# Two ternary chunks move from attention A2 to the expert stage F1, whose nine chunks start at block 4

## The chip, the cores and the metric

One Trainium2 chip, 8 cores. Each core computes two of the sixteen sequences; nothing passes between cores. The time is that of the slowest core, in microseconds (us).

## The reference

Four layers, each an attention (A0 to A3) over a fixed context and then a feed-forward part (F0 to F3), both added to the running `x` (16 x 128 x 256, float32). F0, F1 and F3 are mixtures of experts plus a shared expert, all computed densely here. F2 has ternary weights, which the kernel must derive from float32 weights itself, group of 64 by group of 64:

```
x = x + _L1_ffn_ref(_layernorm(x), ...)            # F1: 32 experts of 128 columns, shared of 256
x = x + _L2_xattn_ref(_layernorm(x), ctx_512, ...) # A2
x = x + _L2_ffn_ref(_layernorm(x), ...)            # F2
def ternary_quant(w_fp32, g=64):
    w_g = w_fp32.astype(bfloat16).reshape(-1, g)
    scale = clip(mean(abs(w_g), axis=-1, keepdims=True), 1e-08, None)
    q = clip(round(w_g / scale), -1, 1)
    return (q * scale).reshape(w.shape)            # value; the gradient does not matter
```

## The kernel before

The five engines run programs written out by hand, tied by semaphores. Each engine takes its instructions strictly in order, so an instruction that waits holds everything behind it. The stages follow each other: A0, F0, A1, F1, A2, F2, A3, F3.

**F1** is a loop of 34 blocks (block `i` is one expert, or half of the shared one). In block `i` TensorE (PE) makes 12 matmuls for gate and up (L1475, L1477; the weights are split in a high part WH and a low part WL), then the down product of block `i-2` (L1516), which waits until VectorE (DVE) has added the down product of block `i-4` to X (semaphore `y`). ScalarE (ACT) makes `SIL` from the gate (L795), and splits the high part WH of the weights eight blocks past its down product, which in block `i` is index `i+19` (L664). GpSimd (POOL) then makes their low part WL (L543) and, in blocks 8, 11, 14 and 17, keys for A2. DVE multiplies `AV = B * SIL` (L1123), and then adds the down product of block `i-3` to X (L1155, two instructions). TensorE's transposes for A2's keys (L1439) stand in blocks 11, 14, 17 and 20, and ACT's copies of them (L787) in blocks 12, 15, 18 and 21.

**The ternary weights** are made in 12 chunks of 128x512. A chunk is loaded into one of two buffers `QA`; ACT makes its absolute value `QU` (step Qa, L718) and sign `QG` (Qg, L721); TensorE sums the groups with one bf16 matmul (L1342); DVE makes the scale `QS` (Qs, L1051), a difference and a comparison (Qd, L1055, L1058), a sum and a product (Qr, L1061, L1064) and the weights `WQ` (Qo, L1068). In F0 and F1 the table `QUANT_AT` says at which block a chunk starts; its steps lie at 0, 1, 1, 2, 3 and 4 blocks past it. F0 makes 3 chunks (0 to 2), A1 none. In A2 `with_quant` puts the steps between the stages of attention, and there L1055 and L1061 run on POOL (L574, L577); the product of the matmul takes one of the two banks B4 and B5 that the transposes of the queries use in turn, in the order of the list `TURNED`. A turn of PE waits until the one two before it has been read.

**The loads** all go through the queue of SyncE (SP), which is also in order. For weight index `idx` it waits until POOL has made the low part of index `idx-4`, and issues the load of WS (L403), then that of WD (L409), and then that of a chunk (L413) if this is its turn. The rule for chunk `c` in F1 is

```
after = F1.w + QUANT_AT[F1][0][before - TQ_F0 - TQ_A1] + 3 + AHEAD + RAW   # before = c - 2
```

with `F1.w` 14, `AHEAD` 5 and `RAW` 4: the load of chunk `c` follows the weight load that POOL's work in block (start of chunk `c-2`) + 3 lets go.

Of the kernel before, what the change touches and what calls it, by code (L numbers as in the profile page):

```python
# [119 lines left out]
SPLIT_IN_A0, SPLIT_IN_WC = 4, 6  # L120
F1_EARLY, F3_EARLY = range(19, 22), range(53, 56)
H_START, H_EVERY = 11, 3
TQ_F0, TQ_A1, TQ_F1 = 3, 0, 7
BEFORE_A2 = TQ_F0 + TQ_A1 + TQ_F1
ORDER = {"A0": with_others(order(2), [("H", i, 0) for i in range(SPLIT_IN_A0)] + [("L", 0, 0)], H_START, H_EVERY),
         "A1": with_others(with_quant(order(4), range(TQ_F0, TQ_F0 + TQ_A1), 4), [("H", i, 0) for i in F1_EARLY], 18, 12),
# [19 lines left out]
F0 = Experts(NB8, 0, 0, 1, 0)  # L146
F1 = Experts(NB32, NB8, NB8, 3, 1)
# [83 lines left out]

QUANT_AT = {F0: (range(3, 3 + 3 * TQ_F0, 3), 0), F1: ((5, 8, 12, 15, 19, 22, 26), TQ_F0 + TQ_A1)}

QUANT_STEPS = (("Qa", 0), ("Qg", 1), ("Qs", 1), ("Qd", 2), ("Qr", 3), ("Qo", 4))

# [1 line left out]
def ge(eng, semaphore, value):  # L239

    if value > 0:
        eng.wait_ge(semaphore, value)


def build(nc, x, ctx, lw, bias_c, bias_r, bias_g, wb, qw, out):
    stack = ExitStack()
    with stack:
# [123 lines left out]
        def quant_stages(f, i):  # L371

            if f not in QUANT_AT:
                return []
            steps, first = QUANT_AT[f]
            return [(stage, first + steps.index(i - late)) for stage, late in QUANT_STEPS if i - late in steps]
# [17 lines left out]
        def _(sp):  # L394
# [26 lines left out]
            for idx in range(RAW, NW):  # L421
# [9 lines left out]
                for c in range(2, N_TQ):  # L431
                    before = c - 2
                    if before < TQ_F0:
                        after = QUANT_AT[F0][0][before] + 3 + AHEAD + RAW
                    elif before < TQ_F0 + TQ_A1:
                        after = F0.n - 1 + AHEAD + RAW
                    elif before < BEFORE_A2:
                        after = F1.w + QUANT_AT[F1][0][before - TQ_F0 - TQ_A1] + 3 + AHEAD + RAW
                    else:
# [826 lines left out]
        def _(pe):  # L1266
# [14 lines left out]
            def keys(name, bank):  # L1281
                j = key_index(name)
                pe.wait_ge(S.kx, j + 1)
                for n in range(UNITS):
                    last = nc.tensor.transpose(bank[:, tokens(n)], KX[:, tokens(n)].bitcast(F32), IDENT[:])
                last.then_inc(S.kt, 1)
# [155 lines left out]
            def experts(name):  # L1442
# [116 lines left out]
                for i in range(f.n + behind):  # L1559
# [15 lines left out]
                    if f is F0 and i == KEYS1_AT:  # L1575
                        ge(pe, S.q_s, sum(1 for j in QUANT_AT[F0][0] if j + 1 < KEYS1_AT))
                        keys("A1", B[5])
# [113 lines left out]
```

## Time and profile before

| | us |
|---|---|
| median of 3 runs | 317.06 (316.56 to 318.42) |
| the profiled execution | 315.59 |
| its span on the slowest core (core 5) | 313.9 (313.1 to 313.9 over the cores) |
| PE busy in the span | 294.1 (94%) |
| DVE, ACT, POOL busy | 203.9, 158.9, 129.6 |
| mean granted clock of TensorE | 0.995 of 2.4 GHz, all cores |

Starts of instructions are us from the start of the span, and every row below is of core 5. F1 runs from about 107 to 192, A2 from about 197 to 220, and F2 from 227. "Busy" sums the durations of instructions, which overlap a little on each engine, so what one costs in a queue is read from the start of it to the start of the next.

### The profile page before, as it was taken

To read this page: it belongs to the slowest core of one execution; us is meant where nothing else is said; L and a number is where in the kernel's file an instruction comes from. 1 tells how busy PE (TensorE), PEld (TensorE's weight loads), DVE (VectorE), ACT (ScalarE), POOL (GpSimd) and SP (SyncE) were. 2 spreads that over 40 slices of the span, in tenths; PEclk is the share of its full clock that TensorE was granted. 3 is DMA by queue.
4 is the path that set the end of the run, shared out by engine and by line. 5 is a ranking of instruction groups with operands and counts; after the bars stand their busy time and mean duration, and the time that the engine had idled before them with its cause. 6 is when DMAs were issued, how large, how long until landed. Compare 5 with 4: busy or idle time off the path is not lost.

```text
span 313.9 us, 6213 instructions; the slowest of 8 cores (313.1 to 313.9 us)
## 1 busy us (share of the span) xinstructions
PE 294.1 (94%) x2102; PEld 242.1 (77%) x2102; DVE 203.9 (65%) x527; ACT 158.9 (51%) x338; POOL 129.6 (41%) x218
## 2 busy tenths in 40 slices
PE   6798989999999999999999998999999999999996
PEld 4656988886555799999999986777798555699994
DVE  4645765798943476989989876564576865444232
ACT  3694553762686534566664433566274477343410
POOL 5094985892130016877756562050102221003600
PEclk9999999999999899999999999999999999999999
DMA  6564362865031006677778883000000031003200
GB/s 149 186 142 146 103 158 67 219 180 133 0 102 33 1 19 163 177 200 198 191 173 212 200 205 82 2 2 0 0 3 1 2 100 36 0 5 99 69 0 33
DMA packets 21038, 29.76 MB, mean 95 GB/s; under 512 B 2832, under 2 KB 11408, under 8 KB 20880
## 3 DMA queue, kind: packets, MB, share of 16 engines
q1 hardware_dynamic: 21008, 29.37, 36.4%
q8 instruction: 17, 0.28, 0.4%
q14 instruction: 13, 0.11, 0.1%
HBM read 29.10 MB, written 0.26 MB: 94 GB/s over the span
## 4 chain that ended last, share of the span: by engine, by line
PE 78%; DVE 8%; ACT 6%; issue 5%; DMA 1%; POOL 1%; SPq 0%; DVEq 0%; ACTq 0%; POOLq 0%
PE B L1475 18%; PE B L1516 9%; PE B L1477 9%; PE B L1518 5%; PE B L1279 5%; PE B L1393 4%; PE B L1376 4%; PE B L1367 4%; PE B L1354 3%; PE B L1428 2%; PE B L1472 2%; DVE QX L1086 2%; PE B L1335 1%; DMA X<-x 1%; PE B L1492 1%
## 5 line engine op out<-in xcount | busy, mean ns | idle before, releaser
L543 POOL TENSOR_TENSOR WL<-WS,WH 128x256 fp32r<-128x256 f32 x124 | 89.1, 743 | 87.2 <-ACT WH L664 86.5
L1475 PE MATMUL B<-XT,WH 128*128 128x256 f32 x496 | 110.6, 303 | 1.3 <-DVE AV L1123 1.3
L1475 PEld LDWEIGHTS B<-XT,WH 128*128 128x128 f32 x496 | 82.8, 191 | 3.3 <-DVE AV L1123 1.5
L795 ACT ACTIVATE SIL<-B 128x256 f32<-128x256 f32 x70 | 27.0, 385 | 76.6 <-PE B L1475 73.1
L1477 PE MATMUL B<-XT,WL 128*128 128x256 f32 x248 | 65.2, 284 | 0.0
L1123 DVE TENSOR_TENSOR AV<-B,SIL 128x256 f32<-128x256 f32 x70 | 29.4, 422 | 34.6 <-PE B L1475 30.0
L1477 PEld LDWEIGHTS B<-XT,WL 128*128 128x128 f32 x248 | 47.6, 192 | 1.1
L1086 DVE TENSOR_REDUCE QX<-B 128x4 fp32r<-128x512 f32 x48 | 31.5, 688 | 15.1 <-PE B L1367 14.4
L664 ACT CAST WH<-WS 128x512 fp32r<-128x512 f32 x62 | 37.7, 617 | 0.0
L1516 PE MATMUL B<-WD,AV 128*128 128x256 f32 x136 | 34.9, 380 | 0.5 <-DVE X L1155 0.5
L747 ACT ACTIVATE EX<-B 128x512 f32<-128x512 f32 x48 | 29.0, 604 | 12.5 <-PE B L1376 8.3
L1279 PE MATMUL B<-KS_A,IDENTR 128*128 128x512 f32 (+1 forms) x124 | 34.6, 397 | 0.0
L479 POOL TENSOR_TENSOR RS<-VE,HALF 128x1 f32<-128x1 f32 x16 | 9.1, 570 | 51.7 <-DVE VE L883 51.7
L1155 DVE SCALAR_TENSOR_TENSOR X<-B,WGT,X 128x256 f32<-128x256 f32 x60 | 26.0, 474 | 0.1
L1516 PEld LDWEIGHTS B<-WD,AV 128*128 128x128 f32 x136 | 23.2, 189 | 3.0 <-DVE AV L1123 0.9
L1279 PEld LDWEIGHTS B<-KS_A,IDENTR 128*128 128x128 f32 x124 | 21.2, 189 | 4.3 <-issue 1.6
L1354 PE MATMUL B<-IDENT,QX 128*128 128x128 f32 x128 | 19.5, 276 | 3.7 <-ACT KS_A L676 1.9
L1518 PE MATMUL B<-WD,AV 128*128 128x256 f32 x88 | 21.9, 379 | 0.0
L1393 PE MATMUL B<-EX,VU_A 128*32 128x128 f32 x384 | 20.4, 285 | 0.7 <-ACT EX L747 0.7
L1354 PEld LDWEIGHTS B<-IDENT,QX 128*128 128x128 f32 x128 | 14.8, 140 | 7.6 <-ACT KS_A L676 2.4
L1376 PE MATMUL B<-QXT,KS_A 128*128 128x512 f32 x40 | 19.7, 492 | 1.0 <-ACT QXT L740 1.0
L1367 PE MATMUL B<-KS_A,QXT 128*128 128x512 f32 (+1 forms) x48 | 16.6, 398 | 1.6 <-ACT QXT L733 0.6
(191 smaller groups left out, 438.2 us busy)
## 6 DMA issues: line engine op xcount, KB each, us to landing
WS<-wb SPq DMA_DIRECT2D x62, 256.0 KB, 3.6
WD<-wb SPq DMA_DIRECT2D x62, 128.0 KB, 3.9
QA<-qw SPq DMA_DIRECT2D x12, 256.0 KB, 4.9
LW<-lw SPq DMA_DIRECT2D x1, 1072.0 KB, 9.8
X<-x SPq DMA_DIRECT2D x2, 128.0 KB, 3.1
out<-X SPq DMA_DIRECT2D x2, 128.0 KB, 2.0
BC<-bias_c SPq DMA_DIRECT2D x1, 128.0 KB, 9.5
CTX<-ctx SPq DMA_DIRECT2D x1, 64.0 KB, 2.2
```

The costliest lines, as they stand in the source:

```text
L543: last = nc.gpsimd.tensor_tensor(WL[:, idx % RING, cols], WS[:, idx % RAW, cols], WH[:, idx % RING, cols].bitcast(F32), ALU.subtract)
L664: nc.scalar.copy(WH[:, idx % RING], WS[:, idx % RAW]).then_inc(S.whi, 1)
L1086: nc.vector.tensor_reduce(maxima, of_step, AX, ALU.max).then_inc(S.mx, 1)
L1123: nc.vector.tensor_tensor(AV[:, n % HELD], B[2 + n % 2][:, 0:T], SIL[:, n % 3], ALU.mult).then_inc(S.mul, 1)
L1279: nc.tensor.matmul(bank[:, 0:of.shape[1]], by, of, start=True, stop=True)
L1354: last = nc.tensor.transpose(bank[:, tokens(j)], QX[:, n, tokens(j)].bitcast(F32), IDENT[:])
L1376: last = nc.tensor.matmul(B[2 + s % 2][:], KS1[a.keys][:, n, tokens(s)], QXT2[:, n % 2], start=True, stop=True)
L1393: last = nc.tensor.matmul(B[6 + n % 2][bass.ts(j, STRIP), tokens(s)], values_of, EX[:, (q0 + s) % 4, tokens(j)], start=True, stop=True, sk ...
L1475: last = nc.tensor.matmul(bank[:, 0:T], WH[:, k, at], x, start=first, stop=final)
L1477: nc.tensor.matmul(bank[:, 0:T], WL[:, k, at], x, start=False, stop=False)
L1516: last = nc.tensor.matmul(B[4 + n % 2][:, bass.ts(t, D)], hidden, WD[:, idx % RING], start=True, stop=True)
L1518: last = nc.tensor.matmul(B[6 + t][:, 0:D], hidden, WD[:, idx % RING], start=i == 0, stop=i == f.n - 1)
```

## The change

F1 makes nine chunks (3 to 11) in place of seven, and A2 none. The blocks at which F1's chunks start become 4, 7, 9, 12, 15, 18, 21, 24, 27; they were 5, 8, 12, 15, 19, 22, 26. The loads follow the same table.

```diff
-TQ_F0, TQ_A1, TQ_F1 = 3, 0, 7
+TQ_F0, TQ_A1, TQ_F1 = 3, 0, 9
 BEFORE_A2 = TQ_F0 + TQ_A1 + TQ_F1
...
-QUANT_AT = {F0: (range(3, 3 + 3 * TQ_F0, 3), 0), F1: ((5, 8, 12, 15, 19, 22, 26), TQ_F0 + TQ_A1)}
+QUANT_AT = {F0: (range(3, 3 + 3 * TQ_F0, 3), 0), F1: ((4, 7, 9, 12, 15, 18, 21, 24, 27), TQ_F0 + TQ_A1)}
```

On ACT in F1, before, from block 8 to block 12 (a row SIL opens a block; the QU is that of chunk 5, in block 12):

```order
120 L795 ACTIVATE SIL<-B 128x256
121 L664 CAST WH<-WS 128x512
122 L718 ACTIVATE QU<-QA 128x512
123 L795 ACTIVATE SIL<-B 128x256
124 L664 CAST WH<-WS 128x512
125 L721 ACTIVATE QG<-QA 128x512
126 L795 ACTIVATE SIL<-B 128x256
127 L664 CAST WH<-WS 128x512
128 L795 ACTIVATE SIL<-B 128x256
129 L664 CAST WH<-WS 128x512
130 L795 ACTIVATE SIL<-B 128x256
131 L664 CAST WH<-WS 128x512
```

On ACT in F1, of the change, from block 8 to block 12:

```order
121 L795 ACTIVATE SIL<-B 128x256
122 L664 CAST WH<-WS 128x512
123 L721 ACTIVATE QG<-QA 128x512
124 L795 ACTIVATE SIL<-B 128x256
125 L664 CAST WH<-WS 128x512
126 L718 ACTIVATE QU<-QA 128x512
127 L795 ACTIVATE SIL<-B 128x256
128 L664 CAST WH<-WS 128x512
129 L721 ACTIVATE QG<-QA 128x512
130 L795 ACTIVATE SIL<-B 128x256
131 L664 CAST WH<-WS 128x512
132 L795 ACTIVATE SIL<-B 128x256
```

The QU of chunk 5 stands in block 9 now (row 126), three blocks sooner than before (where it is behind the last row shown).

On SP's queue in F1, before, from the loads of index 29 on (QA is chunk 5's load):

```order
63 L403 DMA WS<-wb 128x512
64 L409 DMA WD<-wb 128x256
65 L403 DMA WS<-wb 128x512
66 L409 DMA WD<-wb 128x256
67 L403 DMA WS<-wb 128x512
68 L409 DMA WD<-wb 128x256
69 L413 DMA QA<-qw 128x512
```

On SP's queue in F1, of the change, the same stretch and the next load of a chunk:

```order
65 L403 DMA WS<-wb 128x512
66 L409 DMA WD<-wb 128x256
67 L413 DMA QA<-qw 128x512
68 L403 DMA WS<-wb 128x512
69 L409 DMA WD<-wb 128x256
70 L403 DMA WS<-wb 128x512
71 L409 DMA WD<-wb 128x256
72 L403 DMA WS<-wb 128x512
73 L409 DMA WD<-wb 128x256
74 L413 DMA QA<-qw 128x512
```

The load of chunk 5 moved up past one pair of weight loads, from behind index 31 to behind index 30, while its reader moved up three blocks. The load of chunk 6 stands behind index 33.

On PE in A2, one piece of the difference (the first of the two group sums; the transposes that follow it later take banks in turn with it):

```order
 L1363 MATMUL B<-MQ,IDENTR 128x512
 L1367 MATMUL B<-KS,QXT 128x256 x2
-L1342 MATMUL B<-QU,GROUP 128x512
 L1378 MATMUL B<-MK,IDENTR 128x512
 L1380 MATMUL B<-QXT,KS 128x128 x4
```

Only the group sum is gone from PE's queue; the second one goes in the same way.

## Rows read from the trace of the kernel before

**Rows 1.** Waits of PE in F1, 110 to 190: who waited for whom, total, times, longest.

```profile
PE B L1516 <- DVE X L1155: 0.5, 1, 0.5
```

**Rows 2.** The chain that ended last, in F1: start, us, what.

```profile
121.94 0.86 PE B L1516 x4
122.81 0.22 PE B L1342
...
142.16 0.44 PE B L1439 x4
```

**Rows 3.** Timeline of PE in A2: start, us, instruction [idle before <-releaser].

```profile
203.58 0.62 PE L1354 MATMUL B<-IDENT,QX 128*128 128x128 f32 x4
204.81 0.63 PE L1354 MATMUL B<-IDENT,QX 128*128 128x128 f32 x4 [0.61 <-DVE QS L1051]
205.20 0.48 PE L1363 MATMUL B<-MQ,IDENTR 128*128 128x512 f32 x1
```

**Rows 4.** Timeline of ACT in A2.

```profile
204.27 0.58 ACT L733 CAST QXT<-B 128x512 fp32r<-128x512 f32 x1
```

**Rows 5.** Timeline of DVE in A2.

```profile
202.92 0.69 DVE L1086 TENSOR_REDUCE QX<-B 128x4 fp32r<-128x512 f32 x1 [0.45 <-PE B L1367]
```

**Rows 6.** Timeline of ACT in F1: blocks 6, 9, 10, 12 and 13.

```profile
121.27 0.38 ACT L795 ACTIVATE SIL<-B 128x256 f32<-128x256 f32 x1 [0.87 <-PE B L1475]
...
128.34 0.39 ACT L795 ACTIVATE SIL<-B 128x256 f32<-128x256 f32 x1 [0.87 <-PE B L1475]
...
130.83 0.39 ACT L795 ACTIVATE SIL<-B 128x256 f32<-128x256 f32 x1 [1.07 <-PE B L1475]
...
135.84 0.39 ACT L795 ACTIVATE SIL<-B 128x256 f32<-128x256 f32 x1 [1.83 <-PE B L1475]
...
136.63 0.63 ACT L718 ACTIVATE QU<-QA 128x512 bf16<-128x512 f32 x1
137.16 1.16 ACT L787 CAST KS<-B 64x512 fp32r<-64x512 f32 x2
138.35 0.39 ACT L795 ACTIVATE SIL<-B 128x256 f32<-128x256 f32 x1
138.63 0.61 ACT L664 CAST WH<-WS 128x512 fp32r<-128x512 f32 x1
```

**Rows 7.** Timeline of SP's queue in F1: index 30, index 31, chunk 5.

```profile
126.17 0.33 SPq L403 DMA_DIRECT2D WS<-wb  x1
...
128.47 0.33 SPq L403 DMA_DIRECT2D WS<-wb  x1
...
129.32 0.43 SPq L413 DMA_DIRECT2D QA<-qw  x1
```

**Rows 8.** Landing of QA's loads: all twelve, then those at 129.3 and 136.4.

```profile
DMA to landing us min/median/max: 3.4/4.9/5.7
...
DMA to landing us min/median/max: 4.2/4.2/4.2
...
DMA to landing us min/median/max: 5.3/5.3/5.3
```

**Rows 9.** Timeline of POOL in F1: blocks 9 and 10, block 13.

```profile
130.43 3.45 POOL L543 TENSOR_TENSOR WL<-WS,WH 128x256 fp32r<-128x256 f32 x4
...
139.31 1.42 POOL L543 TENSOR_TENSOR WL<-WS,WH 128x256 fp32r<-128x256 f32 x2 [0.99 <-ACT WH L664]
```

**Rows 10.** Timeline of DVE in F1: end of block 8, block 9.

```profile
127.92 0.80 DVE L1061 TENSOR_TENSOR QS<-QU,QD 128x512 bf16<-128x512 bf16 x1
...
129.10 0.42 DVE L1123 TENSOR_TENSOR AV<-B,SIL 128x256 f32<-128x256 f32 x1
...
130.22 0.68 DVE L1051 TENSOR_SCALAR QS<-B 128x512 bf16<-128x512 f32 x1
130.82 0.90 DVE L1068 TENSOR_TENSOR WQ<-QM,QG 128x512 fp32r<-128x512 bf16 x1
```

**Rows 11.** Busy us of each engine in one stretch: PE, PEld, DVE, ACT, POOL, clock, DMA share.

```profile
160.00:170.00 10.00, 10.00 (x73) 9.46 (x72) 9.84 (x22) 5.04 (x11) 6.32 (x10) 1.00 0.79 200
```

## The prediction

> **What bounds the kernel now.** I read the waits of PE first. In F1 they hold a single entry, 0.5 us in 80 [rows 1]: F1 is as long as PE's own instructions, so each instruction that PE gets there is paid in full, and DVE, ACT and POOL cost nothing as long as they are not late. In A2 the timeline of PE shows one wait that a ternary chunk makes: the transpose at 204.81 stood 0.61 us behind DVE's QS [rows 3]. The timelines of ACT, POOL and SP in F1 then show how late each may be.
>
> **A2, what goes.** The transpose at 204.81 (queries of unit 1, second turn) waited for its bank, which the group sum of chunk 10 had held. Without that turn it follows the transpose at 203.58 by what such a transpose takes, 205.20 - 204.81 = 0.39 [rows 3], so at 203.97. Its other condition, the maxima, is met by 202.92 + 0.69 = 203.61 [rows 5]. The next instruction, at 205.20 before, then waits for ACT's QXT, done at 204.27 + 0.58 = 204.85 [rows 4], and starts at 204.89: 0.31 are gained, and ACT's copy is what is late next. Two group sums go, 0.22 each as in F1 [rows 2]; the second is on the path, the first stands ahead of a product that waits for ACT anyway, so I count 0.1 of it. A2 gives 0.31 + 0.22 + 0.1 = 0.6 us. The bounds are 0 (everything was cover) and 0.61 + 0.44 = 1.05. What DVE, ACT and POOL no longer do in A2 hides under PE there.
>
> **F1, what comes on PE.** Two group sums of 0.22 [rows 2]: 0.44 us.
>
> **F1, the loads.** This is the term that decides. Chunk 5 was used at 136.63 and its load issued at 129.32 [rows 6, 7]: 7.3 us, against a landing that takes 3.4 to 5.7 [rows 8]. Now its QU stands in block 9, and its load follows the weight load at 126.17 by what it followed the one at 128.47, 0.85 us [rows 7]: 127.02. Block 9 begins with the SIL at 128.34, and 0.22 later because a group sum has moved from block 9 to block 8; QU comes 0.79 behind a SIL (136.63 - 135.84) [rows 6], so at 129.35. The cover is 2.3 us. No load of a chunk landed in that.
>
> Chunk 5's own load took 4.2 [rows 8]; it lands at 131.22, and ACT waits 1.9 us. Behind the QU stands the SIL of block 10, 0.53 on (137.16 - 136.63), at 131.78 with 0.03 for the signal, against 130.83 [rows 6]. PE forgives this, but behind the SIL stands the split of index 29: 0.28 later, 0.61 long (138.35, 138.63) [rows 6], and POOL starts 0.07 behind it and takes 1.42 [rows 9]: done at 134.16, where POOL was through with that block at 133.88 [rows 9]. SP issues the weight load of index 33 behind that, at 134.19, and the load of chunk 6 0.85 later, at 135.04. That load took 5.3 at 136.4 [rows 8]: it lands at 140.34. ACT reaches the QU of chunk 6 in block 12 at 135.84 + 0.22 + 0.79 = 136.85, and waits 3.5 us.
>
> **What that does to PE.** A block is 2.28 us (130.83 - 128.34 less one group sum) [rows 6, 2]. SIL of block 13 could start at 135.84 + 0.22 + 2.28 = 138.34. The group sum lies 1.54 behind a block's SIL (122.81 - 121.27) [rows 2, 6], so PE is there at 139.88, and QU ends at 140.34 + 0.03 + 0.63 = 141.0: a first stall of 1.1. Behind QU, ACT still copies KS, 1.19 (138.35 - 137.16): the SIL of block 13 starts at 140.37 + 0.53 + 1.19 = 142.09 and DVE's AV at 142.52. DVE needs 1.12 for AV and two additions (130.22 - 129.10) [rows 10] and 0.08 to finish: X holds the down product of block 10 at 143.7. PE wants that in block 14, ahead of the down product of block 12, which starts 1.54 - 0.86 = 0.68 behind the SIL [rows 2]: 138.34 + 2.28 + 0.22 + 0.68 = 141.52. PE is 2.2 us late, the first stall included. With landings a and b of the two loads the stall is a + b - 7.3 us. The shortest give nothing (3.4 twice, 6.8), the longest 4.1.
>
> From block 15 on chunks lie three blocks apart and the loads keep pace: a chunk's load goes out 0.98 behind a SIL (129.32 - 128.34) and its QU stands two blocks, one group sum and 0.79 behind that SIL, a cover of 4.6 us. At the median 4.9 ACT waits 0.3 there, at the longest 1.1. ACT stood idle 0.87 to 1.07 ahead of a SIL [rows 6], and PE takes a late SIL without loss, as above: I count nothing. The two loads that fed A2 were issued in F1 before too, so DMA has no more to do.
>
> **The sum.** 0.44 + 2.2 - 0.6 = +2.0 us on the profiled 315.59. The profile is 1.5 under the median of the runs; against that, 317.06 + 2.0 = 319.1.
>
> **A rule against the row.** All twelve loads of 256 KB landed 3.4 to 5.7 us behind their issue [rows 8], at a DMA share of 0.79 [rows 11]. The Trainium skill (DMA: Bandwidth & Descriptors, Anatomy of one DMA) gives, fitted on loads that GpSimd issued, about 2.0 us plus the bytes at 436 GB/s. By that page, an estimate, such a load takes 2.6, both chunks arrive nearly in time, and the kernel would come out at the first rival's time. The trace doesn't agree here, with 4.9 in the middle.
>
> **Rivals.**
> *The wait is covered.* If the two landings sum to 7.3 or less, or if PE's queue forgives more than I found, only 0.44 - 0.6 = -0.2 remains: 316.9. For it speaks that PE waited for nobody in F1 though ACT and DVE were often late by a few tenths; against it, that the landings must both be near the shortest. 0.22.
> *DVE becomes the bound of F1.* It was busy 9.84 of 10 us where chunks lie three blocks apart [rows 11]. In block 10 of the change, Qs (0.60) and Qr (1.18) fall together: with 1.12 that is 2.9 us in 2.5 [rows 10]; in block 11 Qd and Qo do. By the same rows a round of three blocks costs DVE about 7.0 to 7.4, and PE 3 x 2.28 + 0.22 = 7.06. DVE may be 1.0 late (the addition that PE asks for is that much early). If each of the four last rounds loses 0.3, and the last is not forgiven, another 1 us comes on top: 320.1. Chance 0.14. WQ took 0.90 where its neighbour took 0.68 for as many elements [rows 10]. The Trainium skill (SBUF — State Buffer, Who interferes with whom) says that a DVE instruction with two SBUF inputs and a GpSimd instruction that reads SBUF lock each other out; POOL works in every block of F1, and that page is a reason for this rival.
> *The other side: A2 was paced by its chunks.* If DVE's chunk work delays the maxima as well, so that its removal lets ACT's QXT come earlier, A2 gives its upper bound twice, once for each chunk: 2.1, and with loads that just arrive the sum is 0.44 - 2.1 = -1.7: 315.4. It decides only if DVE was late with maxima, and it stood idle 0.45 us ahead of the one at 202.92 [rows 5]. 0.04.
>
> **Chances and range.** The forecast, a wait for both loads and a stall of 1 to 3 us, has 0.60. What counts is the slowest of eight cores, so long landings weigh more than short ones. 0.5% is 1.6 us, about what a measurement of this kernel can tell. The forecast's own range is 317.9 to 320.2, and about a sixth of it lies within 0.5%. So faster 0.04, same 0.22 + 0.12 + 0.04 = 0.38, slower 0.58 (the DVE case nearly all there). The range 316.9 to 320.4 takes in the covered case and the DVE case.
>
> **What would show it.** ACT idle ahead of the QU of blocks 9 and 12, by about 2 and 3.5 us, ended by the load of QA. PE's waits in F1: L1342 for ACT's QU about 1 us, L1516 for DVE's X about 1 us, both near 140 to 144, and none of size later. In A2 the wait for QS gone, and A2 shorter by 0.6. I am wrong if the loads land within about 3.6 us each, or if PE waits for DVE after block 20, or if A2 gives over 1 us.

## The result and the profile after

| | before | after |
|---|---|---|
| median, us | 316.84 (14 runs) | 320.87 (14 runs) |
| the profiled execution | 315.59 | 318.65 |
| spans of the cores in it | 313.1 to 313.9 | 313.9 to 316.9 |

The change makes the kernel slower by 1.0%: the ratio of the times is 1.0102, 95% interval 1.0083 to 1.0121, which is +3.2 us or 320.1 (1.0102 x 316.84; disturbed runs are left out of the ratio, not of the medians). Forecast were +2.0 us and 319.1, with a range of 316.9 to 320.4. The direction and most of the steps held; the stall of PE was larger than its term, and it came in part by a path that the prediction had ruled out.

The cores, which before lay within 0.8 us of each other, do so no longer. Span and mean granted clock of each core, after:

```profile
core 1: 316.9 us, clock 0.989
...
core 3: 316.9 us, clock 0.995
...
core 5: 313.9 us, clock 0.999
```

Two cores are the slowest, at different clocks, so there are two things to find. I begin with core 1. The waits of PE in F1 (100 to 196), which answer to [rows 1], and under them ACT's waits in the same stage:

```profile
PE B L1516 <- DVE X L1155: 1.4, 3, 0.7
```

```profile
ACT QU L718 <- DMA QA<-qw: 4.0, 2, 2.2
```

Before, PE had one wait for DVE's X, of 0.5. Now there are three, and ACT has two waits for QA's loads that were not there. On SP's queue, core 1 (to set beside [rows 7]), both loads go out where they were expected, at 126.99 and 135.18 (forecast 127.02 and 135.04):

```profile
126.99 0.43 SPq L413 DMA_DIRECT2D QA<-qw  x1
...
135.18 0.43 SPq L413 DMA_DIRECT2D QA<-qw  x1
```

ACT's timeline, core 1, in blocks 9 and 12 (to set beside [rows 6]):

```profile
131.13 0.63 ACT L718 ACTIVATE QU<-QA 128x512 bf16<-128x512 f32 x1 [1.75 <-DMA QA<-qw]
131.67 0.36 ACT L795 ACTIVATE SIL<-B 128x256 f32<-128x256 f32 x1
...
139.13 0.63 ACT L718 ACTIVATE QU<-QA 128x512 bf16<-128x512 f32 x1 [2.23 <-DMA QA<-qw]
139.67 1.16 ACT L787 CAST KS<-B 64x512 fp32r<-64x512 f32 x2
140.85 0.38 ACT L795 ACTIVATE SIL<-B 128x256 f32<-128x256 f32 x1
```

The SIL of block 10 starts at 131.67, right behind the late QU, and that of block 13 at 140.85, behind the late QU and the copy of KS. The loads landed 4.1 and 3.9 us behind their issue (131.13 - 0.03 - 126.99, and so on; before they took 4.2 and 5.3 [rows 8]). PE's timeline, core 1:

```profile
139.72 1.10 PE L1516 MATMUL B<-WD,AV 128*128 128x256 f32 x4 [0.67 <-DVE X L1155]
...
142.67 1.10 PE L1516 MATMUL B<-WD,AV 128*128 128x256 f32 x4 [0.21 <-DVE X L1155]
```

The wait at 142.67 is the forecast one, behind chunk 6. That at 139.72 is not. It wants the two additions that stand behind block 12's AV; the SIL of block 12 was done at 136.4, before ACT waited for chunk 6. DVE's timeline, core 1 (to set beside [rows 10]):

```profile
132.12 0.42 DVE L1123 TENSOR_TENSOR AV<-B,SIL 128x256 f32<-128x256 f32 x1 [0.52 <-ACT SIL L795]
...
136.31 0.41 DVE L1055 TENSOR_TENSOR QD<-QS,QU 128x512 bf16<-128x512 bf16 x1
...
137.24 1.22 DVE L1068 TENSOR_TENSOR WQ<-QM,QG 128x512 fp32r<-128x512 bf16 x1
138.38 0.41 DVE L1123 TENSOR_TENSOR AV<-B,SIL 128x256 f32<-128x256 f32 x1
138.72 0.86 DVE L1155 SCALAR_TENSOR_TENSOR X<-B,WGT,X 128x256 f32<-128x256 f32 x2
```

DVE had waited at 132.12 for the SIL that chunk 5 made late. Then its steps of chunks 4 and 5 stand close together up to block 11 (QD at 136.31 and WQ at 137.24 are of the last three), and it comes to block 12's AV 2.0 us behind the SIL. The chain that ended last, core 1 from 128 to 150, goes through chunk 6's load, the copy of KS behind its QU, and the SIL behind that; a transfer of QA has 18% of that stretch:

```profile
135.18 3.93 DMA QA<-qw
...
139.67 0.56 ACT KS L787
...
140.85 0.38 ACT SIL L795
```

Core 3 is worse off. Its loads landed after 5.3 and 4.9 us, and PE stopped for chunk 5 itself, at its group sum; PE's timeline, core 3:

```profile
132.73 0.38 PE L1342 MATMUL B<-QU,GROUP 128*128 128x512 bf16 x1 [0.77 <-ACT QU L718]
...
140.48 0.89 PE L1516 MATMUL B<-WD,AV 128*128 128x256 f32 x3 [0.66 <-DVE X L1155]
...
144.25 1.10 PE L1516 MATMUL B<-WD,AV 128*128 128x256 f32 x4 [0.97 <-DVE X L1155]
```

**A2.** Waits of PE from 196 to 225; core 5 before, and under it core 1 after:

```profile
PE B L1354 <- DVE QS L1051: 0.6, 1, 0.6
PE B L1363 <- ACT QXT L733: 0.4, 1, 0.4
```

```profile
PE B L1363 <- ACT QXT L733: 0.7, 2, 0.4
```

The wait for QS, which [rows 3] showed at 204.81, is gone; a wait of 0.27 for ACT's copy has come in its place, as forecast. A2, from its first L1354 to F2's first matmul, took 30.43 to 30.47 us before and 29.95 to 29.99 now: -0.48.

**The clock.** The profile's windows give the granted clock of a stretch (after the busy times). After, core 1 from 106 to 110 (start of F1) and from 277 to 281 (start of F3), and under it core 3 from 277 to 281 (its clock from 106 to 110 is 0.57 as well; its F3 starts at 278.89):

```profile
106.00:110.00 4.00, 3.95 (x22) 3.98 (x23) 1.72 (x6) 1.89 (x3) 0.00 (x0) 0.60 0.02 4
277.00:281.00 4.00, 4.00 (x22) 4.00 (x22) 1.77 (x12) 1.85 (x3) 0.00 (x0) 0.57 0.02 4
```

```profile
277.00:281.00 4.00, 3.38 (x28) 3.09 (x28) 1.52 (x8) 2.22 (x4) 0.00 (x0) 1.00 0.02 4
```

At such a place PE runs at 1.2 GHz for 3.4 us and makes 22 or 23 matmuls in 4 us, where the cores without a fall (4, 5 and 7) make 34 to 36. In the profiled execution of before every core had one such fall, between 106.0 and 107.2, and none at 277. After, core 5 had none at all, core 3 one at F1, cores 1 and 2 one at F1 and one at F3. F1, from its first gate product to the start of its last down product, is 82.14 us long without a fall and 83.64 with one, and F3, to the end of the span, about 38.0 and 39.5 (both in the second experiment): one fall costs 1.5 us. So core 1's 3.1 us over its own 313.8 of before are 1.9 in F1, 1.7 in F3, whose code was not changed, and -0.5 in A2; core 3's 3.2 over 313.7 are 3.8 in F1, -0.5 in A2 and small differences elsewhere.

F3 is longer for another reason too. In every kernel with the moved chunks, and on all eight cores (in experiment 10, on the chip with the lower clock, on six), PE has this wait 12 to 14 us into F3, and in no kernel without them (before, 4, 5 and 8). Waits of PE after, core 1, 275 to 312, and under them DVE's timeline, core 5:

```profile
PE B L1492 <- DVE AV L1130: 0.2, 1, 0.2
```

```profile
287.47 0.42 DVE L1130 TENSOR_TENSOR AV<-B,AV 128x256 f32<-128x256 f32 x1 [0.25 <-DVE AV L1123]
```

Before, the same instruction of DVE followed the one ahead of it without the 0.25. From its first gate product to its last down product, F3 takes 34.90 us on cores without a fall, against 34.57 before: 0.3 us that the prediction did not have. Why DVE pauses there stays open.

With the falls taken out (1.5 us each), F1 was 81.75 before on every core (83.25 with its fall), and what it is after, less 81.75 and less 0.4 for the two group sums, is the stall of PE (a and b are the landings of chunks 5 and 6):

| core | landings of chunks 5, 6 | ACT waits | F1 without fall | stall | a + b - 7.3 |
|---|---|---|---|---|---|
| 0 | 5.0, 3.9 | 2.65, 3.08 | 85.1 | 2.9 | 1.6 |
| 1 | 4.1, 3.9 | 1.75, 2.23 | 83.6 | 1.5 | 0.7 |
| 2 | 4.5, 4.1 | 2.12, 2.45 | 84.0 | 1.8 | 1.3 |
| 3 | 5.3, 4.9 | 2.93, 3.15 | 85.6 | 3.4 | 2.9 |

Cores 4 to 7 had stalls of 2.9, 2.2, 2.7 and 2.4 at a + b - 7.3 of 2.4, 1.7, 1.6 and 1.0. Part of the long landings lies in the issue: on cores 0 and 6 the issue of chunk 5's load alone took 2.1 of its 5.0 and 1.6 of its 4.8 us, on the others 0.43.

### The profile page after: what moved, and what is told of

The parts are those of the page before. It is cut to its first block, busy times and chain, and to the rows that moved or that the text cites. A ratio compares the mean times of both kernels' runs of the same rounds, so it can differ in the third digit from the quotient of the medians.

```text
span 316.9 us, 6215 instructions; the slowest of 8 cores (313.9 to 316.9 us)
## 1 busy us (share of the span) xinstructions
PE 296.5 (94%) x2102; PEld 243.7 (77%) x2102; DVE 205.2 (65%) x531; ACT 158.8 (50%) x338; POOL 125.9 (40%) x214
## 4 chain that ended last, share of the span: by engine, by line
PE 75%; DVE 8%; ACT 7%; issue 5%; DMA 3%; POOL 1%; SPq 0%; DVEq 0%; ACTq 0%; POOLq 0%
PE B L1475 17%; PE B L1516 9%; PE B L1477 8%; PE B L1518 5%; PE B L1279 5%; PE B L1393 4%; PE B L1376 4%; PE B L1367 4%; PE B L1354 3%; PE B L1428 2%; PE B L1472 2%; DVE QX L1086 2%; PE B L1335 1%; DMA X<-x 1%; DMA QA<-qw 1%
## 5 line engine op out<-in xcount | busy, mean ns | idle before, releaser
L543 POOL TENSOR_TENSOR WL<-WS,WH 128x256 fp32r<-128x256 f32 x124 | 90.4, 753 | 89.9 <-ACT WH L664 89.2
L1475 PE MATMUL B<-XT,WH 128*128 128x256 f32 x496 | 112.0, 305 | 1.3 <-DVE AV L1123 1.3
L1475 PEld LDWEIGHTS B<-XT,WH 128*128 128x128 f32 x496 | 84.0, 194 | 3.6 <-DVE AV L1123 1.5
L1477 PE MATMUL B<-XT,WL 128*128 128x256 f32 x248 | 66.2, 288 | 0.0
L1477 PEld LDWEIGHTS B<-XT,WL 128*128 128x128 f32 x248 | 48.3, 195 | 1.1
L1354 PE MATMUL B<-IDENT,QX 128*128 128x128 f32 x128 | 19.3, 275 | 3.1 <-ACT KS_A L676 1.8
L1354 PEld LDWEIGHTS B<-IDENT,QX 128*128 128x128 f32 x128 | 14.8, 140 | 6.7 <-ACT KS_A L676 2.3
L1098 DVE RECIPROCAL RD<-B 128x8 f32<-128x8 f32 (+1 forms) x16 | 3.7, 233 | 22.3 <-PE B L1428 22.3
```

The source lines that it names most:

```text
L543: last = nc.gpsimd.tensor_tensor(WL[:, idx % RING, cols], WS[:, idx % RAW, cols], WH[:, idx % RING, cols].bitcast(F32), ALU.subtract)
L1354: last = nc.tensor.transpose(bank[:, tokens(j)], QX[:, n, tokens(j)].bitcast(F32), IDENT[:])
L1475: last = nc.tensor.matmul(bank[:, 0:T], WH[:, k, at], x, start=first, stop=final)
L1477: nc.tensor.matmul(bank[:, 0:T], WL[:, k, at], x, start=False, stop=False)
```

## The experiments

Three theories at first. **Loads**: F1 is longer because chunks 5 and 6 arrive late. **DVE** (the rival): nine chunks, bunched in blocks 10 and 11, make DVE late whatever the loads do. **Clock**: the clock of the changed kernel falls more often, whatever the loads do. Ratios are to the kernel before, run beside it on the same chip. The first four kernels shared one chip, the next four a second one.

**1. The nine chunks spread evenly.**

```diff
-F1: ((4, 7, 9, 12, 15, 18, 21, 24, 27), TQ_F0 + TQ_A1)
+F1: ((4, 7, 10, 13, 16, 19, 22, 25, 28), TQ_F0 + TQ_A1)
```

> The change with its nine chunks in F1 spaced evenly, at blocks 4, 7, 10, 13, 16, 19, 22, 25, 28. DVE, ACT and PE do the same work in F1; only the two close gaps (5 blocks between a chunk and the next but one) are gone, so every load has a cover of two blocks and more, about 4.6 us. Theory 1 (late loads): no wait of ACT over 1 us for QA, no stall of PE in F1 over 0.5 us; F1 is 83.3 + 0.4 to 0.9 us on a core whose clock falls once in it, the kernel 0 to 0.5 us beside the one before. Theory 2 (DVE is the bound with nine chunks): F1 stays 2 to 3 us longer than before, with waits of PE for DVE late in F1. Theory 3 (the clock of the changed kernel falls more often, whatever the loads): the time stays 2 to 4 us above before with F1 no longer than by 0.5 us on most cores.

Measured: 316.91, ratio 1.0010 (0.9998 to 1.0022). Waits of PE in F1, core 0, the one where ACT waited most for QA in total (three times, 2.6 us, 1.2 at most), and under them ACT's longest single wait of this run, for chunk 6 on core 6:

```profile
PE B L1516 <- DVE X L1155: 0.5, 1, 0.5
```

```profile
140.60 0.63 ACT L718 ACTIVATE QU<-QA 128x512 bf16<-128x512 f32 x1 [1.69 <-DMA QA<-qw]
```

The expectation had no wait of ACT over 1 us; there were four (1.15, 1.16, 1.52 and 1.69). They cost PE nothing: on every core it has the one wait that it had before, and F1 without a fall is about 82.2 us. Nine chunks fit into F1, and ACT may wait up to 1.69 us at these places.

**2. The loads earlier, the chunks where the change has them.**

```diff
-after = F1.w + QUANT_AT[F1][0][before - TQ_F0 - TQ_A1] + 3 + AHEAD + RAW
+after = F1.w + QUANT_AT[F1][0][before - TQ_F0 - TQ_A1] + 1 + AHEAD + RAW
```

> The change with its table as it is, and in F1 each chunk's load two blocks earlier in SP's queue (1 in place of 3 in the rule). Theory 1 (late loads): cover of 6.9 us in place of 2.3, no wait of ACT for QA, PE's stall near 142 us gone or under 0.5 us (the clump of DVE steps in blocks 10 and 11 stays), time within 0.5 us of before. Theory 2 (DVE): F1 still 2 to 3 us longer. Theory 3 (clock): still 2 us or more above before with F1's stall gone.

Measured: 316.74, ratio 1.0008 (0.9994 to 1.0021). ACT waits for no load in F1, PE's only wait there for X is again 0.5, and F1 is 82.14 us on cores without a fall. The bunch in blocks 10 and 11 is in this kernel too. The slowdown is thus that of the loads; DVE as the bound falls, and so does the clock: four cores still have a fall at F1 or F3 here. That the bunch makes a late load dearer is not excluded: here the bunch is without a late load, in 1 a wait of 1.69 is without the bunch, and each alone costs nothing.

**3. Only chunk 5 close.** Chunk 5 at block 9, all others as in 1, so that one load is late.

```diff
+F1: ((4, 7, 9, 13, 16, 19, 22, 25, 28), TQ_F0 + TQ_A1)
```

> The change with chunks at blocks 4, 7, 9, 13, 16, 19, 22, 25, 28: chunk 5's load still has the short cover of 2.3 us, chunk 6's has a block more. Theory 1 as the prediction put it: ACT waits 1.5 to 2 us for chunk 5 and PE loses nothing from that alone; for chunk 6 ACT waits about 1 us and PE loses 0 to 0.5 us. So the time is within 0.5 us of the one with even chunks. If a single late load is what costs, F1 is 1 us or more longer than in that one.

Measured: 318.72, ratio 1.0081 (1.0052 to 1.0109). This contradicts the prediction's "PE forgives this". ACT waited 0.98 to 2.70 us, according to the core. Where it was 1.2 or less, F1 kept 82.2 us without fall; at 1.60 to 1.96 it had 0.5 to 1.6 more; at 2.70, on core 4, 2.4 more. ACT's timeline of core 4, and PE's under it:

```profile
131.75 0.63 ACT L718 ACTIVATE QU<-QA 128x512 bf16<-128x512 f32 x1 [2.70 <-DMA QA<-qw]
132.29 0.37 ACT L795 ACTIVATE SIL<-B 128x256 f32<-128x256 f32 x1
```

```profile
132.65 0.37 PE L1475 MATMUL B<-XT,WH 128*128 128x256 f32 x1 [0.66 <-ACT SIL L795]
...
140.28 1.10 PE L1516 MATMUL B<-WD,AV 128*128 128x256 f32 x4 [0.66 <-DVE X L1155]
...
143.06 0.67 PE L1516 MATMUL B<-WD,AV 128*128 128x256 f32 x2 [0.25 <-DVE X L1155]
```

PE first waits for a bank that the late SIL holds, and then twice for X, 8 and 10 us later. The bunch stands behind this late load as well. The load itself was late for a reason that I had not in my sum; SP's queue, core 4:

```profile
126.19 2.46 SPq L409 DMA_DIRECT2D WD<-wb  x1
128.69 0.43 SPq L413 DMA_DIRECT2D QA<-qw  x1
```

The issue of a load of 128 KB held SP for 2.46 us, where it takes 0.43 elsewhere.

**4. The kernel before, with the loads of chunks 5 and 6 two blocks later.**

```diff
-after = F1.w + QUANT_AT[F1][0][before - TQ_F0 - TQ_A1] + 3 + AHEAD + RAW
+after = F1.w + QUANT_AT[F1][0][before - TQ_F0 - TQ_A1] + (5 if c in (5, 6) else 3) + AHEAD + RAW
```

> The kernel before, with nothing changed but the loads of chunks 5 and 6, which go out two blocks later in SP's queue, two blocks ahead of their use, as in the change. No chunk moves and DVE has no more to do. Theory 1 (late loads): ACT waits about 2 and 2 to 3 us for QA in blocks 12 and 15 and PE stalls by 1 to 2.5 us near blocks 15 to 17; the time is 1 to 3 us above before. Theory 2 (DVE) and theory 3 (clock): no difference over 0.3 us.

Measured: 321.5, ratio 1.0168 (1.0143 to 1.0193), which is +5.3 us where 1 to 3 were expected. With no chunk moved and A2 at 30.45 us, late loads alone make the slowdown, and more of it. ACT's waits were no longer than in the change (2.4 and 2.9 us in the mean of the cores, against 2.2 and 2.9), but here both are paid: with the falls taken out, F1 is longer by the sum of the two waits less 1.5 to 1.6 on every core, in the change by the sum less 2.3 to 2.8. Waits of ACT and of PE in F1, core 5:

```profile
ACT QU L718 <- DMA QA<-qw: 6.8, 2, 4.0
```

```profile
PE B L1342 <- ACT QU L718: 2.5, 2, 1.9
PE B L1516 <- DVE X L1155: 2.5, 3, 1.0
```

**5. The same, with chunk 5's load alone.**

```diff
+after = F1.w + QUANT_AT[F1][0][before - TQ_F0 - TQ_A1] + (5 if c == 5 else 3) + AHEAD + RAW
```

> The kernel before with the load of chunk 5 alone two blocks later (cover 2.3 us); chunk 6's load as before. Here no two chunks lie close, so DVE's steps don't fall together behind the late chunk. The prediction's step (PE forgives one late chunk): ACT waits 1.5 to 3 us in block 12, and F1 is no longer than before by over 0.3 us on most cores. Against it, from the run with only chunk 5 close: that wait cost F1 0 to 2.4 us there. If PE stalls here by 0.5 us or more at waits of 2 us, one late chunk is enough; if not, it needs the DVE steps of the close chunk behind it (blocks 10 and 11).

Measured: 320.38, ratio 1.0124 (1.0098 to 1.0150), with waits of ACT of 2.0 to 4.4 us. Here the QU stands in block 12, with the copy of KS behind it. F1 less the falls was longer than 81.75 by ACT's wait less 0.7 to 0.8 on every core: 2.00 us of waiting gave 1.2, 4.36 gave 3.6. Waits of PE in F1, core 5, where ACT had waited 4.03:

```profile
PE B L1342 <- ACT QU L718: 1.9, 1, 1.9
PE B L1516 <- DVE X L1155: 1.5, 2, 1.0
```

**6. The change with early loads, and two wide matmuls ahead of F1 and F3.** The second question was the clock. PE's timeline after, core 1, shows what PE did before the fall at 106.7; the rows ahead of 277 read the same, with 8 columns in place of 32:

```profile
104.84 0.38 PE L1320 MATMUL B<-RW,XT 128*128 128x32 f32 x2
...
106.05 0.25 PE L1320 MATMUL B<-RW,XT 128*128 128x32 f32 x1 [0.55 <-ACT XT L697]
...
106.71 0.46 PE L1475 MATMUL B<-XT,WH 128*128 128x256 f32 x1
106.97 0.42 PE L1477 MATMUL B<-XT,WL 128*128 128x256 f32 x1
```

For two microseconds it makes router products of 32 columns, and waits 0.55 in between. The products behind them take 0.21 from start to start in place of 0.12. The edit puts two products of 512 columns, whose result nobody reads, into that wait, behind the second tile's transposes (indentation is left out, and the earlier loads are the edit of 2):

```diff
+elif name in FIRST_TILE_EARLY:
+    keep_clock(2, B[1], IDENTR[:], KS1["A1"][:, 0])
```

> The change with early loads (1 in place of 3 in the rule), and two more matmuls of 512 columns that nothing reads, on PE behind the transposes of the second tile ahead of F1 and of F3, where PE waits 0.55 us for ACT. On half of the cores the granted clock fell to half for 3.4 us right behind that place, after the narrow matmuls of the router, and F1 or F3 was then 1.5 us longer. If wide matmuls there keep the clock: fewer falls at 106 and 277 us, the slowest core 1 to 1.5 us shorter, 315.2 to 315.8 us against 316.7 before. If two are too few: the same falls, and the time within 0.3 us of the run with early loads alone.

Measured: 314.79, ratio 0.9942 (0.9918 to 0.9965): the only kernel with the moved chunks that is faster than the one before. The same stretch of PE on core 1, and its windows:

```profile
105.04 0.71 PE L1279 MATMUL B<-KS_A,IDENTR 128*128 128x512 f32 x2
```

```profile
106.00:110.00 4.00, 4.00 (x35) 4.00 (x35) 2.21 (x11) 2.28 (x4) 0.00 (x0) 1.00 0.00 0
...
277.00:281.00 4.00, 4.00 (x32) 3.87 (x31) 1.94 (x10) 1.16 (x3) 0.00 (x0) 1.00 0.11 28
```

All eight spans lie between 312.1 and 312.8, and no core has a fall at 106 or 277. (Two have one near 33, where some cores of other kernels have it as well.)

**7. Six such matmuls.** `keep_clock(6, ...)` in place of 2.

> As the one before, with six such matmuls in place of two (1.4 us of PE, of which 0.55 lie in the wait): F1 and F3 start 0.8 us later each on every core, +1.6 us; if that ends the falls of the clock which two do not end, the slowest core gains 1.5 to 3 us and the sum is -1.4 to +0.1 against early loads alone; if the falls stay, +1.6 us.

Measured: ratio 0.9987 (0.9965 to 1.0009, from four executions), spans 313.0 to 313.8. The falls are gone here too, but six no longer fit into the wait, and each core is about 1 us longer than in 6 (1.6 were expected).

**8. The kernel before with the two matmuls.**

> The kernel before with the two more matmuls ahead of F1 and F3, and nothing else. It says what they are worth by themselves: the same gain as in the changed kernel, 1 to 1.5 us, if the clock is what they act on; no gain if two are too few. Against the changed kernel with early loads and the two matmuls: equal within 0.3 us, since there the two group sums in F1 (0.44) pay for the 0.48 us that A2 got shorter.

Measured: ratio 0.9943 (0.9909 to 0.9978, from two executions), spans 311.7 to 312.5. So all of the gain of 6 is that of the two matmuls. Moving two chunks out of A2, even with the loads put right, gives nothing: 0.4 of group sums and 0.3 in F3 stand against 0.5 of A2, and the spans of 6 are 0.3 longer than these.

**9 to 12. One of the two loads early, in the change.** If a late chunk 5 is forgiven, the change with chunk 6's load alone put right (10, 12) is as fast as 2, and that with chunk 5's alone (9, 11) keeps the loss. Each edit in the rule for `after`: `(1 if c == 5 else 3)`, and `(1 if c == 6 else 3)`.

> The change with the load of chunk 5 alone two blocks earlier; chunk 6 keeps its short cover. From the run with chunk 5 late in the kernel before, where the copy of KS follows QU as it does here behind chunk 6: PE stalls by ACT's wait less 0.8 us. So ACT waits 2 to 3.5 us once, in block 12, and F1 is 1.3 to 2.7 us longer than with all loads early; the time is 1 to 2.5 us above before. If the prediction was right that the whole stall comes by chunk 6 and that chunk 5 only makes chunk 6's load later by 0.3 us, F1 is here within 0.4 us of the change's own.

> The change with the load of chunk 6 alone two blocks earlier; chunk 5 keeps its cover of 2.3 us and is followed by the close steps of DVE in blocks 10 and 11. By the prediction PE forgives this: F1 as with all loads early, the time within 0.3 us of before. By the run with only chunk 5 close: ACT waits 1 to 2.7 us once, and F1 is 0 to 2.4 us longer, by 1.5 us where the wait is over 1.6. The sum of the two single stalls may be more than the change's own, since a PE that is late already waits less for chunk 6.

Measured: 1.0015 (0.9977 to 1.0052) and 1.0050 (1.0015 to 1.0084), against a kernel before at 323.32. Neither tells anything on the question, as this chip ran at another clock. Window of 9, core 0:

```profile
120.50:135.50 15.00, 15.00 (x92) 13.90 (x92) 12.72 (x27) 7.14 (x16) 9.59 (x15) 0.81 0.63 171
```

PE was granted 0.81 of its clock there, in several stretches of F1 and on every core. A block is then longer, and ACT waited less for the one late load: 0.3 to 1.2 us for chunk 5 in 10, against 0.9 to 3.2 on the chip of 12. The same two kernels were run again on another chip:

> The change with only chunk 5's load early, once more: the first time the granted clock in F1 was 0.81 over long stretches on every core, in the kernel before too, PE was slower there, and ACT's waits of 0.7 to 2.6 us were mostly covered. With the clock at full level in F1, and chunk 6's cover as in the change: ACT waits 2 to 3.5 us once, PE stalls by that less 0.8 us, F1 is 1.3 to 2.7 us longer than with all loads early (82.1 us, or 83.6 with one fall of the clock). If the clock is low again, it stays inconclusive.

> The change with only chunk 6's load early, once more, for the same reason. With the clock at full level in F1: ACT waits 1.5 to 2.7 us once, in block 9. By the prediction PE forgives it and F1 is 82.1 us (83.6 with one fall); by the run with only chunk 5 close it is 1.5 us longer where the wait is over 1.6.

Measured: 1.0113 (1.0041 to 1.0185) with chunk 6 late, 1.0092 (1.0047 to 1.0137) with chunk 5 late. On most cores ACT now waits once. With chunk 5 late, F1 without fall was 82.14 us where ACT waited 0.88 or 1.50; at 1.73 it had 1.0 more, at 3.22 (core 1) 2.8 more. Waits of PE in F1 in that last case:

```profile
PE B L1516 <- DVE X L1155: 1.2, 2, 0.7
PE B L1342 <- ACT QU L718: 1.1, 1, 1.1
```

With chunk 6 late, a wait of 0.95 gave a stall of 0.2, and waits of 1.60 to 3.19 gave the wait less 0.7 to 0.8, as in 5 (core 3, which waited 3.68 and for another load too, lost 3.7). A single late load thus costs nearly as much as both. In the change both together don't cost their sum, while in 4, where a copy of KS stands behind both QUs, they do. A reading that no run tests: in the change most of chunk 5's lateness reaches PE only at X, at 137.6 to 140.5, when chunk 6 is late as well.

## Why the prediction was right, and where it was not

**A2, -0.6:** right; -0.48 measured, and ACT's copy is next, as said.

**The group sums, +0.44:** right; F1 without waits for loads went from 81.75 to 82.14, +0.4.

**The two loads are late:** right. Issue times came within 0.15 us on the profiled core, and ACT's waits of 1.5 to 2.9 and 2.2 to 3.6 stand beside the forecast 1.9 and 3.5 (chunk 6's landing was 3.9 to 4.9 in the table, where I had 5.3).

**What that does to PE, +2.2:** that late loads stall PE was right. The size was not, nor a part of the path, and the step that failed is "PE forgives this". I let the lateness of chunk 5 reach PE only through the load of chunk 6, and found it 0.3 us late there. Experiments 3 and 12 show PE stopped by chunk 5 alone as soon as ACT waits 1.6 us or more for it: at the group sum, at the bank of the SIL, or at X eight microseconds later. A wait of 1.9 lies just over that, one of 2.9 far over it. So the stall of about 1 us at the group sum of chunk 6, forecast as a sign, is there on cores 4 and 5 alone, with 0.5 and 0.8; seven of the eight cores had stopped for X at 137.6 to 140.5 already. The formula a + b - 7.3 is too small by 0.5 to 1.3 on the four cores of the table. Besides, on core 0 chunk 6's load went out not at 135.0 but at 136.4, the larger part of it because the issue of the load of WD ahead of it took 1.33 us in place of 0.43. SP's queue, core 0:

```profile
135.04 1.33 SPq L409 DMA_DIRECT2D WD<-wb  x1
136.42 0.43 SPq L413 DMA_DIRECT2D QA<-qw  x1
```

The term measures 1.5 to 3.4 by core. The slowest core sets the time, and on core 3 0.4 + 3.4 - 0.5 = 3.3 comes to the measured +3.2; with 2.2 it was 2.0. That core 1 gets as far with a stall of 1.5 and a second fall is chance. I had written that long landings weigh more than short ones, but took the landings of one core. The time of 320.1 lies at the edge of the forecast's own range of 317.9 to 320.2, and some luck is in that: the range had neither chunk 5's part, nor a second fall, nor the 0.3 us of F3.

**Later chunks cost nothing:** right; on core 1 ACT waited for QA twice in all, on cores 4 and 5 a third time, and no wait of PE stands behind chunk 7 or later but the one that before had too.

**A covered wait (0.22):** it would have needed short landings. The shortest pair in the table is 4.1 and 3.9, a sum of 8.0 where 7.3 was the limit. By the Trainium skill (DMA: Bandwidth & Descriptors, Anatomy of one DMA) such a load takes 2.6 us, an estimate from its fit. The eight landings in the table are 3.9 to 5.3, so the measurement decides against it.

**DVE as the bound (0.14):** refuted by 1 and 2. WQ did take 1.22 us at 137.24 beside POOL's WL, and 0.68 wherever POOL did nothing. That agrees with the lock that the Trainium skill describes (SBUF — State Buffer, Who interferes with whom). With the loads early (2) it cost nothing: DVE's slack paid for it.

**A2 paced by its chunks (0.04):** refuted; A2 gave 0.48, not 2.1.

**Not in the prediction at all:** the 0.3 us of F3, and the falls of the clock. The falls are about as frequent as before: the granted clock, in the mean of all cores over the executions that the ratios count, was 0.992 in the change, and 0.993 in the kernel before beside experiments 1 to 4. They count all the same, because the time is that of the slowest of eight cores, which is a core with a long landing, or with two falls, or with both.

**Open:** why landings differ from core to core by over 1 us at one place in the program (a long issue explains it on cores 0 and 6, not on core 3), why a core has a fall in one execution and not in another, what holds DVE in F3, and whether a late load of 1.6 to 2 us would be paid without the bunch or a copy of KS behind it; no run separates these.

## What to carry to other kernels

When a consumer is moved in an in-order queue, work out its load's issue from the rule that issues it, and the cover that is left; against the longest landing that any core shows, not one core's. A stage whose bounding engine waits for nobody still has slack only up to a size: here a late load cost nothing or 0.2 us up to 1.5 us of waiting. From 1.6 us on it cost all but 0.1 to 1.1 of it where other work of ACT or DVE was crowded behind it, and nothing (at 1.69) where the chunks were spread. Two late loads cost little more than one in the change, and their sum in experiment 4. And a gain of half a microsecond on a moved piece is worth little beside a clock that falls for 3.4 us at the start of two stages: two wide matmuls ahead of each, in a wait, gave back more than the change could have.

## What the runs showed of the hardware

- Behind two microseconds of products of 8 or 32 columns, with a wait of 0.55 us in them, PE's granted clock was 0.5 (1.2 GHz) for 3.4 us on some cores (on a few for 6.9), at a cost of 1.5 us for 3.4. With two products of 512 columns in the wait (experiments 6 and 8) no core showed it at those places.
- On one of the chips all eight cores ran at 0.81 of the clock for stretches of 6 to 22 us in F1 (mean over the span 0.956 to 0.977; cores 4 and 5 had the same stretches, 6 and 7 others), and the kernel before took 323.32 there, against 316.63 to 316.88 on others. The Trainium skill (TensorE: Matmul & The Clock Gate, Seeing it yourself) tells of a peak-current limit that takes a whole die to 13/16 of the clock, which is 0.81. The level agrees; the stretches here were those of pairs of cores, and the other chips did not show it with the same kernels.
- SP's issue of a load took 0.33 to 0.43 us mostly, and up to 2.46 us here and there in F1 (1.33, 1.64, 2.13), with everything behind it on SP late by as much.
- WQ on DVE took 0.68 us with POOL idle and up to 1.22 beside it, and POOL's own instruction for WL grew from 0.73 to 1.19 us.
